# Adding the residual by accumulating writes, and three column chunks made tile by tile

### What is the reference?

```python
x = x + _layernorm(_L0_attn_ref(_layernorm(x), ...))      # x: 8192 x 4096, float32

# second layer: xf = _layernorm(x)
base = xf @ W_base.T + b_base                             # W_base: 4096 x 4096
logits = xf @ W_router.T                                  # 8 experts, the best 2 are taken
rw, sel = jax.lax.top_k(logits, 2)
rw = jax.nn.softmax(rw, axis=-1)
w = jnp.einsum('tk,tke->te', rw, jax.nn.one_hot(sel, 8))
h = jnp.einsum('td,erd->ter', xf, A)                      # rank 16
lora = jnp.einsum('ter,te,eor->to', h, w, B) * 2.0
x = x + _layernorm(base + lora)
```

### What was edited?

The sums of the first layer are stored straight to `out`. The scaled rows are added to them by two accumulating DMA writes for each tile, one for each half of the columns, issued by GpSimd; ScalarE scales in two halves, and VectorE's sum and the reads of `sc_x2` go. Five chunks instead of six are made chunk by chunk. Chunks 5, 6 and 7 are made tile by tile, with a third weight buffer for chunk 7, whose weights are asked for behind those of chunk 2. TensorE makes the first six of these blocks as (5,0) (7,0) (5,1) (7,1) (6,0) (6,1). The blocks of tile 0 go to `fin` directly and through no scratch.

```diff
-HB_ROWS = 6
+HB_ROWS = 5
...
-    sc_x2 = scratch("sc_x2", [8, 128, D])
...
-    wbk = [at("wbk%d" % b, R0 + 32 * b * KB, [128, HC * NT], BF16) for b in range(2)]
-
-
-    fin = [at("fin%d" % b, R0 + (64 + 16 * b) * KB, [128, D]) for b in range(2)]
-    y9 = [at("y9%d" % b, R0 + (96 + 16 * b) * KB, [128, D]) for b in range(2)]
-    bias8 = [at("bias8%d" % b, W0 + (48 + 2 * b) * KB, [128, NT]) for b in range(2)]
-    bfl8 = [at("bfl8%d" % b, W0 + (52 + b) * KB, [128, NT], BF16) for b in range(2)]
+
+    wbk = [at("wbk%d" % b, R0 + 32 * b * KB, [128, HC * NT], BF16) for b in range(3)]
...
+    fin = [at("fin%d" % b, R0 + (112 - 16 * b) * KB, [128, D]) for b in range(2)]
+    bias8 = [at("bias8%d" % b, W0 + (48 + 2 * b) * KB, [128, NT]) for b in range(3)]
+    bfl8 = [at("bfl8%d" % b, o, [128, NT], BF16)
+            for b, o in enumerate((W0 + 54 * KB, W0 + 55 * KB, 0))]
...
-    BLOCKS = [(c, tt) for c in range(HB_ROWS) for tt in range(8)]
-    BLOCKS += [(c, tt) for tt in range(8) for c in range(HB_ROWS, HB_N)]
+    CHUNKWISE = [(c, tt) for c in range(HB_ROWS) for tt in range(8)]
+
+    BLOCKS = CHUNKWISE + [(5, 0), (7, 0), (5, 1), (7, 1), (6, 0), (6, 1)]
+    BLOCKS += [(c, tt) for tt in range(2, 8) for c in range(HB_ROWS, HB_N)]
     BLOCK_AT = {b: j for j, b in enumerate(BLOCKS)}
+    FIRST = {c: BLOCK_AT[c, 0] for c in range(HB_N)}
+
+    ROWWISE = [(c, tt) for tt in range(8) for c in ((5, 7, 6) if tt < 2 else (5, 6, 7))]
+    V8_AT = {b: j for j, b in enumerate(CHUNKWISE + ROWWISE)}
 
     def v8n(c, tt, k):
-        return 2 * BLOCK_AT[c, tt] + k
-
+        return 2 * V8_AT[c, tt] + k
+
+
+    def wb_buf(c):
+        return 2 if c == HB_N - 1 else c % 2
+
+    def wb_count(c):
+        return 16 if c == HB_N - 1 else 16 * (c // 2 + 1)
 
 
     def v9s(tt, k):
-        return 6 * tt + k
+        return 5 * tt + k
...
-            b = c % 2
+            b = wb_buf(c)
...
-                if tt == 0 and hc % 8 == 0:
-                    pe.wait_ge(wb_in[b][hc // 8], 16 * (c // 2 + 1))
+                if j == FIRST[c] and hc % 8 == 0:
+                    pe.wait_ge(wb_in[b][hc // 8], wb_count(c))
...
-            v.wait_ge(bias_in[c % 2], 16 * (c // 2 + 1))
-            if c < HB_ROWS:
+            v.wait_ge(bias_in[wb_buf(c)], wb_count(c))
+            if c < HB_ROWS and tt > 0:
 
                 to = fin[1][:, tt * NT:(tt + 1) * NT]
                 if c > 0:
                     v.wait_ge(f_out[tt], 16 * c)
             else:
+
                 to = fin[tt % 2][:, c * NT:(c + 1) * NT]
                 if tt == 1:
-                    for i in range(8):
+                    for i in range(1, 8):
                         v.wait_ge(f_out[i], 16 * HB_ROWS)
                 elif tt >= 2:
-                    v.wait_ge(o9_out[tt % 2], 16 * (tt // 2))
-            v.tensor_tensor(to, PB[j % 8][:, :], bias8[c % 2][:, :], ALU.add).then_inc(v8, 1)
+                    v.wait_ge(o9_out[tt % 2], 32 * (tt // 2))
+            v.tensor_tensor(to, PB[j % 8][:, :], bias8[wb_buf(c)][:, :], ALU.add).then_inc(v8, 1)
...
-        def total(tt):
-            b = tt % 2
-            v.wait_ge(x9_in[b], 16 * (tt // 2 + 1))
-            v.wait_ge(a9, 2 * tt + 2)
-            v.tensor_tensor(fin[b][:, :], fin[b][:, :], y9[b][:, :], ALU.add).then_inc(v9, 1)
...
-        for c, tt in BLOCKS:
+        for c, tt in CHUNKWISE:
             block(c, tt)
-            if c == HB_ROWS and tt > 0:
-                total(tt - 1)
-            if c == HB_N - 1:
+        for j, (c, tt) in enumerate(ROWWISE):
+            block(c, tt)
+            if j % 3 == 2:
                 statistics(tt)
-        total(7)
...
-            s_.wait_ge(f9_in[b], 16 * (tt // 2 + 1))
-            s_.activation(fin[b][:, :], fin[b][:, :], AF.Identity, bias=m[:, 6:7],
-                          scale=m[:, 4:5]).then_inc(a9, 1)
+            if tt > 0:
+                s_.wait_ge(f9_in[b], 16 * ((tt + 1) // 2))
+            for h in range(2):
+                o = slice(h * D // 2, (h + 1) * D // 2)
+                s_.activation(fin[b][:, o], fin[b][:, o], AF.Identity, bias=m[:, 6:7],
+                              scale=m[:, 4:5]).then_inc(a9, 1)
 
...
-            sp.dma_start(sc_x2[tt], a_all[:, tt * D:(tt + 1) * D]).then_inc(x2_out[tt % 2], 16)
+
+            sp.dma_start(out_hbm[tt * 128:(tt + 1) * 128, :],
+                         a_all[:, tt * D:(tt + 1) * D]).then_inc(x2_out[tt % 2], 16)
...
         sp.wait_ge(p7, 8)
         bias(0)
         bias(1)
+        bias(7)
         for c in range(HB_ROWS):
             for tt in range(8):
                 sp.wait_ge(v8, v8n(c, tt, 1))
-                sp.dma_start(sc_f[tt][:, c * NT:(c + 1) * NT],
-                             fin[1][:, tt * NT:(tt + 1) * NT]).then_inc(f_out[tt], 16)
-            bias(c + 2)
-            if c == 2:
-                sp.wait_ge(a6, a6s(7, 2))
-                first_rows_in(0)
-                first_rows_in(1)
-        sp.wait_ge(f_out[0], 16 * HB_ROWS)
-        rows_in(0)
+                if tt > 0:
+                    sp.dma_start(sc_f[tt][:, c * NT:(c + 1) * NT],
+                                 fin[1][:, tt * NT:(tt + 1) * NT]).then_inc(f_out[tt], 16)
+            if c + 2 < HB_N - 1:
+                bias(c + 2)
         for tt in range(1, 8):
             sp.wait_ge(f_out[tt], 16 * HB_ROWS)
         sp.wait_ge(v8, v8n(HB_ROWS - 1, 7, 2))
         rows_in(1)
-        for tt in range(8):
-            sp.wait_ge(v9, v9s(tt, 6))
-            sp.dma_start(out_hbm[tt * 128:(tt + 1) * 128, :], fin[tt % 2][:, :]).then_inc(
-                o9_out[tt % 2], 16)
-            if tt + 2 < 8:
-                first_rows_in(tt + 2)
-                sp.wait_ge(o9_out[tt % 2], 16 * (tt // 2 + 1))
-                rows_in(tt + 2)
-        sp.wait_ge(o9_out[0], 64)
-        sp.wait_ge(o9_out[1], 64)
+        for tt in range(2, 8):
+            sp.wait_ge(o9_out[tt % 2], 32 * (tt // 2))
+            rows_in(tt)
+        sp.wait_ge(o9_out[0], 128)
+        sp.wait_ge(o9_out[1], 128)
...
-        for c in range(HB_N):
-            b = c % 2
-            if c == 0:
-                gp.wait_ge(p6, 16)
-            elif c == 1:
-                gp.wait_ge(p6, 24)
-            else:
-                gp.wait_ge(p8, BLOCK_AT[c - 2, 7] + 1)
+        def weights_in(c):
+            b = wb_buf(c)
             for i in range(4):
                 gp.dma_start(wbk[b][:, 8 * i * NT:8 * (i + 1) * NT],
                              w_b_p[4 * c + i]).then_inc(wb_in[b][i], 16)
-            if c < 2:
-                gp.wait_ge(p7, 8)
+
+        def low_rank_in(c):
+            b = wb_buf(c)
             gp.dma_start(bfl8[b][:, :], b_fl[:, c * NT:(c + 1) * NT]).then_inc(bf_in[b], 16)
-        gp.wait_ge(o9_out[0], 64)
-        gp.wait_ge(o9_out[1], 64)
+
+        gp.wait_ge(p6, 16)
+        weights_in(0)
+        gp.wait_ge(p7, 8)
+        low_rank_in(0)
+        weights_in(1)
+        low_rank_in(1)
+
+        gp.wait_ge(x2_out[0], 64)
+        gp.wait_ge(x2_out[1], 64)
+        gp.wait_ge(p8, BLOCK_AT[0, 7] + 1)
+        weights_in(2)
+        low_rank_in(2)
+        weights_in(7)
+        gp.wait_ge(p7h, 8)
+        low_rank_in(7)
+        for c in range(3, HB_N - 1):
+            gp.wait_ge(p8, BLOCK_AT[c - 2, 7] + 1)
+            weights_in(c)
+            low_rank_in(c)
+
+        for tt in range(8):
+            for h in range(2):
+                o = slice(h * D // 2, (h + 1) * D // 2)
+                gp.wait_ge(a9, a9s(tt, 2 + h))
+                gp.dma_start(out_hbm[tt * 128:(tt + 1) * 128, o], fin[tt % 2][:, o],
+                             accum_op=ALU.add).then_inc(o9_out[tt % 2], 16)
+        gp.wait_ge(o9_out[0], 128)
+        gp.wait_ge(o9_out[1], 128)
```

More of the change, by code:

```diff
@@ L195, in build_core_program @@
     lora_in = sem("lora_in")
-    wb_in = [[sem("wb_in%d%d" % (b, i)) for i in range(4)] for b in range(2)]
-    bf_in = [sem("bf_in0"), sem("bf_in1")]
-    bias_in = [sem("bias_in0"), sem("bias_in1")]
+    wb_in = [[sem("wb_in%d%d" % (b, i)) for i in range(4)] for b in range(3)]
+    bf_in = [sem("bf_in%d" % i) for i in range(3)]
+    bias_in = [sem("bias_in%d" % i) for i in range(3)]
     f_out = [sem("f_out%d" % i) for i in range(8)]
-    x9_in = [sem("x9_in0"), sem("x9_in1")]
     f9_in = [sem("f9_in0"), sem("f9_in1")]
@@ L577, in pe_mid, with a9s @@
         pe_route(pe, 7)
-    BLOCKS = [(c, tt) for c in range(HB_ROWS) for tt in range(8)]
-    BLOCKS += [(c, tt) for tt in range(8) for c in range(HB_ROWS, HB_N)]
+    CHUNKWISE = [(c, tt) for c in range(HB_ROWS) for tt in range(8)]
+    BLOCKS = CHUNKWISE + [(5, 0), (7, 0), (5, 1), (7, 1), (6, 0), (6, 1)]
+    BLOCKS += [(c, tt) for tt in range(2, 8) for c in range(HB_ROWS, HB_N)]
     BLOCK_AT = {b: j for j, b in enumerate(BLOCKS)}
+    FIRST = {c: BLOCK_AT[c, 0] for c in range(HB_N)}
+    ROWWISE = [(c, tt) for tt in range(8) for c in ((5, 7, 6) if tt < 2 else (5, 6, 7))]
+    V8_AT = {b: j for j, b in enumerate(CHUNKWISE + ROWWISE)}
     def v8n(c, tt, k):
```

(27 more changed lines are left out.)

### What does the profiler show before the change?

One profiled execution on the slowest core, in us unless ns is written; L12 is line 12 of the kernel. 1 busy time (PEld: TensorE's weight loads), 2 busy tenths in 40 slices (PEclk: granted clock), 3 DMA queues, 4 the chain that ended last, 5 costly groups with the idle time before them and its releaser, 6 DMA issues.

```text
span 4604.5 us, 55878 instructions; the slowest of 8 cores (4564.8 to 4604.5 us)
## 1 busy us (share of the span) xinstructions
PE 4323.0 (94%) x20472; PEld 2000.7 (43%) x20472; DVE 2524.6 (55%) x3693; ACT 494.6 (11%) x692; POOL 239.5 (5%) x457
## 2 busy tenths in 40 slices
PE   5989999999999999999999999999999999379985
PEld 3434444444444444444444444444444445234432
DVE  5564554544545445445467777657777755731123
ACT  4330000000000000000100000010000002420002
POOL 0000000000000000000000000000000000000000
PEclk9999999999999999999999999999999999689998
DMA  6876555555555555555776767877777776755668
GB/s 183 170 173 121 108 110 101 106 112 106 105 102 108 114 100 107 108 108 107 184 163 157 161 159 168 209 178 168 166 163 165 160 187 188 236 149 120 154 155 293
DMA packets 158521, 682.59 MB, mean 148 GB/s; under 512 B 12464, under 2 KB 70064, under 8 KB 108976
## 3 DMA queue, kind: packets, MB, share of 16 engines
q0 software_dynamic: 65232, 356.61, 44.8%
q1 hardware_dynamic: 93024, 322.40, 20.6%
HBM read 912.73 MB, written 122.81 MB: 225 GB/s over the span
## 4 chain that ended last, share of the span: by engine, by line
PE 84%; DMA 9%; DVE 4%; issue 1%; SPq 1%; ACT 1%; DVEq 0%; POOL 0%; ACTq 0%; POOLq 0%
PE P L469 73%; PE P L610 8%; PE P L523 2%; DMA lx<-t_sb 2%; DMA sc_x<-a_all 1%; DMA out<-fin 1%; DMA slot<-hx 1%; PE P L358 1%; DMA lacc<-sc_p 1%; SPq L1210 1%; DMA xraw<-x_in 1%; DMA wbk<-w_b_p 1%; DMA xm<-x_in 1%; DMA raw_d<-w_dn_p 1%; DVE fin L1003 1%
## 5 line engine op out<-in xcount | busy, mean ns | idle before, releaser
L469 PE MATMUL P<-slot,ws_d 128*128 128x512 bf16 x5040 | 1114.5, 381 | 15.5 <-DMA slot<-hx 10.5
L469 PE MATMUL P<-XS,ws 128*128 128x512 bf16 x3728 | 829.9, 379 | 0.0
L469 PEld LDWEIGHTS P<-slot,ws_d 128*128 128x128 bf16 x5040 | 494.2, 98 | 617.1 <-issue 27.8
L736 DVE TENSOR_TENSOR ws<-raw,raw 128x2048 bf16<-128x2048 bf16 x308 | 377.2, 1225 | 464.3 <-PE P L469 464.3
L469 PE MATMUL P<-XQ,ws 128*128 128x512 bf16 x2496 | 554.9, 381 | 13.4 <-DVE ws L736 7.9
L469 PEld LDWEIGHTS P<-XS,ws 128*128 128x128 bf16 x3728 | 364.8, 98 | 439.8
L469 PE MATMUL P<-XS,raw 128*128 128x512 bf16 x2464 | 544.4, 379 | 0.1
L610 PE MATMUL P<-wbk,XQ 128*128 128x512 bf16 x2048 | 459.7, 383 | 19.5 <-DMA wbk<-w_b_p 19.5
L736 DVE TENSOR_TENSOR ws_d<-raw_d,raw_d 128x1152 bf16<-128x1152 bf16 x448 | 338.5, 756 | 214.7 <-PE P L469 148.7
L469 PE MATMUL P<-slot,raw_d 128*128 128x512 bf16 x2016 | 453.5, 379 | 0.0
L469 PEld LDWEIGHTS P<-XQ,ws 128*128 128x128 bf16 x2496 | 244.9, 98 | 311.0 <-issue 19.0
(11 more groups left out here) (142 smaller groups left out, 2501.0 us busy)
## 6 DMA issues: line engine op xcount, KB each, us to landing
raw<-w_ff_p POOLq DMA_DIRECT2D x155, 1024.0 KB, 14.0
raw_d<-w_dn_p POOLq DMA_DIRECT2D x224, 576.0 KB, 9.9
slot<-hx SPq DMA_DIRECT2D x98, 1152.0 KB, 12.9
hx<-HB SPq DMA_DIRECT2D x39, 896.0 KB, 4.5
wbk<-w_b_p POOLq DMA_DIRECT2D x32, 1024.0 KB, 22.8
hx<-CB SPq DMA_DIRECT2D x24, 896.0 KB, 14.5
xraw<-x_in SPq DMA_DIRECT2D x8, 2048.0 KB, 20.5
sc_p<-acc SPq DMA_DIRECT2D x16, 1024.0 KB, 4.7
```

Of the source, the lines that this page charges most:

```text
L469: inst = pe.matmul(bank[BANK_OF[i]][:, :], wt[:, o + k * 128:o + (k + 1) * 128], x[:, k * NT:(k + 1) * NT], start=(k == 0 and not ADDS[i]) ...
L736: v.tensor_tensor(to[:, 0:n], x, y, op).then_inc(vw, 1)
```

### How long did it take before?

| what | value |
|---|---|
| median of 3 runs | 4623.89 us (4614.05 to 5448.33) |
| profiled execution, its own time | 4605.99 us |
| its span, slowest core (core 6) | 4604.5 us |
| spans of the eight cores | 4564.8 to 4604.5 us |
| TensorE busy | 4323.0 us, 94% |
| VectorE busy | 2524.6 us, 55% |
| ScalarE busy | 494.6 us, 11% |
| the 16 DMA engines, 4500 to 4530 us | 97% busy, 315 GB/s |
| the same, 4560 to 4605 us | 61% busy, 238 GB/s, no matmul |

### What did the forecast say?

TensorE was taken to bound the last stage until the last weights are wanted, the transfers after that. The stall's 26.6 us and the tail's 25 made 51 us, about 50 kept: 4574 us, range 4548 to 4615.

### Faster or slower?

The edit saved 1.0% of the run time.

The changed kernel takes 0.9896 of the time before, 95% interval 0.9879 to 0.9912, some 48 us of 4619. The median of its six runs is 4747.73 us, but in three of them the cores of one die were granted a lower clock, so the comparison counts the other three (4564.31, 4567.03 and 4578.81 us), and the profile, of a run of 4916.64 us with cores 0 to 3 near 0.90, is read on cores 4 to 7, above all on core 6.

The account below looks back on a forecast made before the run.

Parts of the forecast that it names:

- The sum: Whole kernel: 26.6 us from the stall and another 25 from the tail make 51 us, of which about 50 kept.
- minus 26.6 us: Last stage, 4416.28 to 4457.10: TensorE's wait for the last weights goes, so the last matmul ends near 4531.
- The tail, 22 us instead of 47: From the last matmul to the end of the span: 22 us instead of 47, another 25 off.
- The 8 us of bias, statistics and scaling: Behind the last matmul: about 8 us of this work, ahead of the last half's write.
- the last half's write: End of the tail: the write of the last half takes 12 to 16 us.
- The accumulating write: Last stage: estimated at twice the plain store's 11.1 us, so 22 us for 2 MB.
- The strongest case for a slower kernel: Accumulating writes at a quarter of plain rate, some 40 us a tile, outlast TensorE: about 4720 us; slower by over 2%, 0.07.
- The rows read back: Tail, reads for each tile: a quarter fewer of the scaled rows' bytes return.
- The cycle of a buffer, 38 us against 42.7: Tail: with write, scaling and read back a buffer cycles in about 38 us, under the 42.7 that TensorE gives it.
- No stall with chunk 7's weights early and four blocks ahead of chunk 6's: Last stage: a third buffer takes chunk 7's weights early, four blocks (28.5 us) hide chunk 6's; no stall expected.
- What bound the stage before: TensorE until the last weights are wanted, then the transfers: each buffer of rows waits for its 2 MB store (7.90 us).

### Why the prediction came near, and where its reasoning failed

The forecast time was near, and one step of the reasoning behind it was wrong. The main cause of the 48 us gained is that three chunks instead of two are made tile by tile, with their weights there in time. That gives each tile 21.4 us of TensorE's work instead of 14.2, more than the about 16 us for which its transfers need the DMA engines. (That is an estimate: 8.8 us measured with plain writes in the same places, and 7.3 us for the addition.) So the bound moves from the DMA engines to TensorE. Before, TensorE needed 14.2 us for a tile and a tile left every 16.7 us, with the DMA engines 91 to 97% busy from 4500 to 4560 us.

Four kernels that all have the accumulating writes and no sum on VectorE show it. This is the length of the last stage in each, in us, where the kernel before takes 526.0:

| made tile by tile | last weights late, TensorE stalls | last weights in time, or nearly |
|---|---|---|
| two chunks | 544.0 | 540.2 |
| three chunks | 511.5 | 483.0 |

The third chunk is worth 32.5 us with the stall and 57.2 without it. The end of the stall is worth 3.8 us with two chunks and 28.5 with three.

- **The sum.** I had forecast 51 us, kept 50, and named 4574 us; the three runs that are compared took 4564 to 4579. The ratio of the forecast, 4574 to 4623.89, is 0.9892, the measured one 0.9896. On core 6 the stage shrank from 531.7 to 483.8 us, by 47.9.
- **The step that failed: "minus 26.6 us" for the stall, as a term of its own.** I had read 40.8 us for two blocks whose work is 14.2, and entered the difference as a gain, though I had also said that the transfers bound what follows. TensorE did lose it, the kernel did not. With the order of the last blocks changed alone, the stall went but for 2.7 us, the matmuls ended 20.8 us sooner and the tail grew by 23.3 us: ratio 0.9994, within the uncertainty of no change. In the whole change the matmuls do take 27.2 us less and the tail 18.7 us less (medians over the cores), so the two terms look as if they had come true. But neither term shortens the kernel with its own part of the change alone. With the accumulating writes alone the tail grew by 15.5 us, from 45.2 to 60.7, and the kernel became 0.22% slower (0.10 to 0.34). The two come together only with the third chunk, which had no term of its own in the sum. That the sum came out so near is in part luck.
- **The tail, 22 us instead of 47.** It is 25.7 us on core 6. The 8 us of bias, statistics and scaling came true (8.3 us to the last issue); the last half's write was sized at 12 to 16 us and took 17.4. That is the whole miss of 3.7 us, and the tail shrank by 21 us there and not by 25.
- **The accumulating write.** I had estimated twice a plain store's time, 22 us for 2 MB, with no row behind the factor. Two halves with a median of 12.5 us each, issued 2 us apart, land within about 14.5 us of the first issue (19.4 us for the last tile). In the time of the DMA engines the price is 2.3 times the plain one, an estimate: with plain writes in the same places they worked 66 us for the same 24.8 MB, and 125 us with accumulating ones. The strongest case for a slower kernel, a quarter of a plain store's rate, is ruled out.
- **The rows read back.** I had counted a quarter fewer bytes; 1.25 MB for each tile instead of 1.5 is a sixth.
- **The cycle of a buffer, 38 us against 42.7.** This was the step that carried the result, though it stood as a side condition. VectorE still waited three times for an accumulating write, 25.5 us in all and the last time until 4463.5 us, and it did not hold up TensorE; from 4466 us on it waits for no write.
- **No stall with chunk 7's weights early and four blocks ahead of chunk 6's.** It held, but narrowly: 0.28 us were lost on core 6. With chunk 7's weights asked for late again the stall came back and cost 28.5 us of stage, ratio 0.9957 instead of 0.9896. So TensorE's time in this stage is worth its full price after the change and was worth nothing before.
- **What bound the stage before.** I had said that the transfers bound it, with VectorE waiting for each 2 MB store. Two readings were open: too much to transfer, or stores that go one at a time because the sum of a tile stands in VectorE's order behind a block that waits for the store of the tile before. With the sum put ahead, VectorE's waits for stores fell from 45.3 to 1.2 us, a store took 16.9 us instead of 11.1, and the ratio was 0.9995. It was the load of the transfers and not their order.

What is not settled: the third chunk was never tried with the sum left on VectorE and plain stores. Three weight buffers and two buffers of first rows do not fit beside each other in SBUF, so the accumulating writes may be what makes the room for it rather than a gain in themselves. That is argued from the sizes and not shown. The third chunk also brings a sixth fewer bytes to read back for each tile, and the kernels that have it write the blocks of tile 0 to `fin` and not through scratch. What these two are worth was not measured apart from the longer work of TensorE.

### What carries over to other kernels?

Before a stall or a tail is entered in the sum, ask what else would end at the same time. As long as the transfers for each tile take longer than its matmuls in the stretch behind it, TensorE's lost time is worth little or nothing, as it was here before the change. The number to compare is each tile's transfer time against each tile's TensorE time in that stretch. The busy share of the DMA engines does not tell the two cases apart: it was 91% with two chunks, where the end of the stall was worth 3.8 us, and 90% in the middle of the changed kernel's tiles, where it was worth 28.5. Moving work from the part that is bound by TensorE into the part that is bound by transfers, as the third chunk did, can be worth more than either saving. And a wait for a store that vanishes by reordering says nothing when the transfers are at their limit: here they just took longer.

### What did the runs show of the hardware?

- An accumulating write to HBM cost the DMA engines an estimated 2.3 times a plain one, and the GB/s do not show it: for the same 24.8 MB the engines worked 66 us with plain writes and 125 us with accumulating ones. They were 90% busy at 189 GB/s with such writes, and 100% at 334 GB/s with copies and plain stores alone.
- The median time to landing of a 1 MB half rose by more than that, from 4.7 to 12.5 us, and to 16.8 us with the accumulating writes alone and two chunks made tile by tile.
- GpSimd was busy 848 ns with the issue of an accumulating write and 531 ns with that of a plain one of the same shape.
